# Expert token rows that carry their slot name as a 257th column, and an earlier clip in the second layer's feed-forward

## What was changed

- XN_ROWS has a 257th column; a row that POOL scatters brings its name with it, 1028 bytes in place of 1024. `slots_in` becomes three tensors of 257 columns, one per expert layer. Both choices of a token are scattered from the same row, so the column holds the first choices' names for the first 8 scatters and is overwritten with the second choices' by DVE: DVE waits, at the end of `route`, until the first 8 have landed, and POOL waits for DVE before the ninth.
- The scatters of names and their read-back are gone. Names now come with the fetched rows; `keep_names` casts them on DVE. Blocks that PE gathers have no fetched rows, so SP reads their names alone (NAMES_FIRST, 4 bytes an element).
- In l2f PE gathers block 1 too (`by_products` is 2), so only block 2 is fetched at the start.
- b2 is loaded as a full tile of 128 rows x 1 KB, into three buffers; ACT's step is a plain copy, and DVE adds b2 when it moves the result out of PSUM. `fetch_down` waits for PE's down product instead of ACT's copy, `fetch_rows` for DVE's instead of PE's step.
- Blank slots, 257 columns wide for three tensors, are written by POOL in the first attention layer: 9 rounds of a copy and 3 DMAs, each round waiting for the one before; SP's slot and name clears are gone (the four of `by_choice` stay). The buffer used for it is cleared by a DVE memset in the first block.
- In l1f the clip of group 0 stands between the statistics of group 1 and its two norm passes.
- Small scratch arrays of `route` lie in HT[0]; a load of values into XN_ALL is written in pieces of 1 KB.

```diff
+    XN_ROWS = sb("XN_rows", [P, TILES, D + 1])
+    XN_ALL, XN_NAMES = XN_ROWS[:, :, 0:D], XN_ROWS[:, :, D]
...
-            sp.dma_start(slots_in[bass.ds(t * CLEARING, CLEARING), :].rearrange("(p a) d -> p (a d)", a=4),
-                         zeros[0:CLEARING // 4, :]).then_inc(SLOTS_CLEARED, 16)
...
+    def a2_pool(pool):
...
+        for n in range(CLEARINGS):
...
+            if n:
+                pool.wait_ge(BLANKS_STORED, 48 * n)
+            nc.gpsimd.tensor_copy(blank[:, 0:rows, D], NO_NAMES[:, first:first + rows]).then_inc(S("blank named"), 1)
+            pool.wait_ge(S("blank named"), n + 1)
+            for slots_in in slots_in_of:
+                nc.gpsimd.dma_start(slots_in[0:SLOTS, :].rearrange("(p a) d -> p a d", p=P)[:, first:first + rows, :],
+                                    blank[:, 0:rows, :]).then_inc(BLANKS_STORED, 16)
...
+        by_products = 1 if capacity else 2
...
-            sp.dma_start(B2[n % 2], rows[0:1, BOTH + HB:EXPERT_ROW].rearrange("o (q p) -> p (o q)", p=P),
-                         allow_slow_non_contiguous=True).then_inc(S(f"w2 {n % 2}"), 16)
+            sp.dma_start(B2[n % 3], rows[:, BOTH + HB:EXPERT_ROW]).then_inc(S(f"w2 {n % 2}"), 16)
...
                 sp.wait_ge(SCATTERED, 16 * 2 * TILES * (turn + 1))
-                fetch_rows(sp, 1)
-                fetch_rows(sp, 2)
+                for n in range(by_products, 3):
+                    fetch_rows(sp, n)
+                for n in range(by_products):
+                    for u, (at, m) in enumerate(parts):
+                        sp.dma_start(NAMES_FIRST[0:m, n, u:u + 1], slots_in[n * size + at:n * size + at + m, D:D + 1],
+                                     allow_slow_non_contiguous=True).then_inc(S("names of slots"), 16)
...
-                        sp.wait_ge(S("slots turned"), n + 2)
+                        sp.wait_ge(S("slots here"), DC * (n + 2))
...
-                        sp.wait_ge(S("yT"), DC * (n + 1))
+                        sp.wait_ge(S("down"), DC * (n + 1))
+                        if n:
+                            sp.wait_ge(S("y"), n * n_parts)
                         fetch_down(sp, n + 2, expert)
-                    if n == 1:
-                        sp.wait_ge(NAMED, 16 * 2 * TILES * (turn + 1))
...
                 for n in range(2 * TILES):
+                    if n == TILES:
+                        pool.wait_ge(S("second names"), 1)
                     nc.gpsimd.indirect_dma_start(slots_in[:, :], bass.IndirectOffsetOnAxis(ap=SLOT_TO[:, n:n + 1], axis=0),
-                                                 XN_ALL[:, n % TILES, :], None).then_inc(SCATTERED, 16)
-                for n in (1, 2):
-                    pool.wait_ge(S(f"rows {n % 2}"), rows_loaded(n))
-                for n in range(2 * TILES):
-                    nc.gpsimd.indirect_dma_start(slot_names[:, :], bass.IndirectOffsetOnAxis(ap=SLOT_TO[:, n:n + 1], axis=0),
-                                                 CHOICE_NAMES[:, n:n + 1], None).then_inc(NAMED, 16)
-                pool.wait_ge(S("names of slots"), 16 * n_parts)
+                                                 XN_ROWS[:, n % TILES, :], None).then_inc(SCATTERED, 16)
...
-                    if n + 1 < blocks:
+                    if n + 1 < by_products:
+                        gather(n + 1)
+                    elif n + 1 < blocks:
                         turn_slots(n + 1)
...
+                    dve.wait_ge(SCATTERED, 16 * TILES * (2 * turn + 1))
+                    nc.vector.tensor_copy(XN_NAMES, CHOICE_NAMES[:, TILES:2 * TILES]).then_inc(S("second names"), 1)
...
                 def keep_slots(n):
                     dve.wait_ge(S("slots turned"), n + 1)
+                    if n >= by_products:
+                        keep_names(n, lambda u, m: ROWS[n % 2][0:m, u, D:D + 1])
...
-                        nc.vector.tensor_copy(Y[n % 2][0:m, u, :], y_at(u, m)).then_inc(S("y"), 1)
+                        nc.vector.tensor_tensor(Y[n % 2][0:m, u, :], y_at(u, m), B2[n % 3][0:m, :], ALU.add).then_inc(S("y"), 1)
...
-        norm_hidden(0)
+        in_turn(norm_hidden(0))
         scale_hidden(0)
-        norm_hidden(1)
+        second = norm_hidden(1)
+        next(second)
         clip_hidden(0)
+        in_turn(second)
         scale_hidden(1)
```

More of the change, by code:

```diff
@@ L641, in _ @@
             c.go(nc.vector.memset(W1Q[:], 0.0))
+            c.go(nc.vector.memset(W2Q[:], 0.0))
             dve.wait_ge(S("loaded"), 32)
@@ L752, in a2_load @@
             sp.dma_start(MASKS[t % 2].rearrange("p b k -> p (b k)"), stacked("mask_f", t)).then_inc(S(f"mask {t % 2}"), 16)
+    def a2_pool(pool):
+        blank = W2Q[:].rearrange("p a b -> p (a b)").bitcast(F32)[:, 0:BLANK_ROWS * (D + 1)].rearrange("p (a d) -> p a d", d=D + 1)
+        for n in range(CLEARINGS):
+            first = BLANK_ROWS * n
+            rows = min(BLANK_ROWS, SLOTS // P - first)
+            if n:
[5 more added lines that the diff above has]
+                                    blank[:, 0:rows, :]).then_inc(BLANKS_STORED, 16)
     def a2_vector(dve):
@@ L1202, in _ @@
             a2_load(sp)
+        @block.gpsimd
+        def _(pool):
+            a2_pool(pool)
         @block.vector
@@ L1246, in experts @@
         B1 = [w[:, BOTH:BOTH + HB] for w in WEIGHTS]
-        B2 = [work(DC), work(DC)]
-        ROWS, Y = [work(n_parts, D), work(n_parts, D)], [work(n_parts, D), work(n_parts, D)]
+        B2 = [work(D) for _ in range(3)]
+        ROWS, Y = [work(n_parts, D + 1), work(n_parts, D + 1)], [work(n_parts, D), work(n_parts, D)]
         SLOTS_T, YT = ([work(DC, size), work(DC, size)] for _ in range(2))
         HT = [work(HB, size), work(HB, size)]
-        ONES_AT = HT[1]
+        ONES_AT = [HT[1]] + [work(TILES, size) for _ in range(by_products - 1)]
         FETCHED = work(TILES, 2, D)
         aside = FETCHED.rearrange("p t k d -> p (t k d)")
-        LG, VALUES, TOP = work(TILES, EXPERTS), work(TILES, EXPERTS), work(TILES, 8)
-        INDEX, INDEXF = work(TILES, 8), work(TILES, 8)
-        CHOICE, RANK, WITHIN = (work(2 * TILES, EXPERTS) for _ in range(3))
-        W, KEPT, SLOT, SPILL = (work(2 * TILES) for _ in range(4))
-        BASE, BLOCKS_OF, UP_TO = work(EXPERTS), work(EXPERTS), work(EXPERTS)
-        BELOW, EXPERT_OF = work(FREE_BLOCKS, EXPERTS), work(FREE_BLOCKS)
+        SLOT, NEAREST = work(2 * TILES), work(TILES)
+        NAMES_FIRST = work(by_products, n_parts)
+        early = Work(HT[0].rearrange("p j s -> p (j s)"))
+        LG, VALUES, TOP = early(TILES, EXPERTS), early(TILES, EXPERTS), early(TILES, 8)
+        INDEX, INDEXF = early(TILES, 8), early(TILES, 8)
+        CHOICE, RANK, WITHIN = (early(2 * TILES, EXPERTS) for _ in range(3))
+        W, KEPT, SPILL = (early(2 * TILES) for _ in range(3))
+        BASE, BLOCKS_OF, UP_TO = early(EXPERTS), early(EXPERTS), early(EXPERTS)
+        BELOW, EXPERT_OF = early(FREE_BLOCKS, EXPERTS), early(FREE_BLOCKS)
+        A8, B8 = early(TILES), early(TILES)
         SLOT_TO = work(2 * TILES).bitcast(I32)
@@ L1263, in experts @@
         IOTA = YT[1][:, 0, :]
-        A8, B8, NEAREST = work(TILES), work(TILES), work(TILES)
         wide = lambda x: x.unsqueeze(2).broadcast_to([P, x.shape[1], EXPERTS])
@@ L1393, in logits, with gather @@
                             lambda i: GATE_W[:, i * EXPERTS:(i + 1) * EXPERTS], DC).then_inc(S("logits"), 1)
-                def gather_first():
+                def gather(n):
+                    if n:
+                        pe.wait_ge(S("slots here"), DC * n)
                     for t in range(TILES):
-                        pe.wait_ge(S("ones at"), t + 1)
+                        pe.wait_ge(S("ones at"), TILES * n + t + 1)
                         for q in range(DC):
-                            last = nc.tensor.matmul(TURNS5[q][:, 0:size], XN_ALL[:, t, q * P:(q + 1) * P], ONES_AT[:, t, :],
+                            last = nc.tensor.matmul(TURNS5[q][:, 0:size], XN_ALL[:, t, q * P:(q + 1) * P], ONES_AT[n][:, t, :],
                                                     start=(t == 0), stop=(t == TILES - 1))
@@ L1459, in _ @@
                     .then_inc(S("counts"), 1)
-                gather_first()
+                gather(0)
                 up(0)
@@ L1484, in keep_down @@
                         act.wait_ge(S("down"), DC * n + q + 1)
-                        nc.scalar.activation(YT[n % 2][:, q, :], DOWNS[q][:, 0:size], ACT.Identity, bias=B2[n % 2][:, q:q + 1])\
-                            .then_inc(S("yT"), 1)
+                        nc.scalar.copy(YT[n % 2][:, q, :], DOWNS[q][:, 0:size]).then_inc(S("yT"), 1)
                 for t in range(TILES):
@@ L1613, in keep_y @@
                 def keep_y(n):
+                    if n < by_products:
+                        dve.wait_ge(S("names of slots"), 16 * n_parts * by_products)
+                        keep_names(n, lambda u, m: NAMES_FIRST[0:m, n, u:u + 1])
+                        c.settle()
                     if n >= 2:
```

(11 more changed lines are left out.)

43 lines of the change are left out of this document (23 added, 20 removed).

## The program it belongs to

```python
# l0f, l2f, l3f: every token goes to its two best experts
xn = layernorm(x)
top2, weight = two_best(softmax(xn @ gate_w))          # per token: 2 experts, 2 weights
for e in range(8):
    rows = tokens_sent_to(e)                           # l0f: at most 320; l3f: at most 269; l2f: all
    y[e] = gelu(rows @ w1[e] + b1[e]) @ w2[e] + b2[e]  # 256 -> 1024 -> 256
x = x + sum(weight_k * y[choice_k])
# l1f: h = layernorm(gelu(...)), scaled per token, rounded, clipped to -128..127, times a ternary matrix, back to scale, added to x
```

## Baseline

| | us |
|---|---|
| median of 3 timed runs | 2004.26 (2000.06 to 2012.15) |
| profiled execution | 2000.88 |
| its span, first to last instruction | 1999.1 |
| PE busy in it | 1599.0 (80%) |
| DVE, ACT, POOL busy | 832.1, 645.9, 323.4 |
| idle time of L348 on expert blocks that ended with a weight load | 24.1 |
| SP's longest wait for names (l2f) | 14.0 |

### One profiled run, no edit

How to read it: one execution, slowest core, us unless ns; L and a number is a source line. 1 busy time by engine, 2 the same in 40 slices (tenths; PEclk the granted TensorE clock), 3 DMA queues, 4 the chain that set the end, 5 groups by cost and what they waited for, 6 DMA issues and landing times. The chain is left out here.

```text
span 1999.1 us, 25712 instructions
## 1 busy us (share of the span) xinstructions
PE 1599.0 (80%) x9566; PEld 1138.5 (57%) x9566; DVE 832.1 (42%) x2456; ACT 645.9 (32%) x1447; POOL 323.4 (16%) x336
## 2 busy tenths in 40 slices
PE   5999999964999398613899979956699936985994
PEld 2566777643677154402477756656699813434883
DVE  4663566645211464795466652240011145333111
ACT  2222455510232143324355543412233312311221
POOL 0000000002421174200222100006111111003411
PEclk9999799985999698855899989978899967856997
DMA  6210000005463500000100000006877530003543
GB/s 237 78 57 11 12 12 12 1 0 217 102 222 132 152 2 1 1 1 0 43 22 23 12 1 0 1 22 166 198 252 251 184 116 16 1 9 130 135 164 108
DMA packets 71687, 155.16 MB, mean 78 GB/s; under 512 B 31473, under 2 KB 49900, under 8 KB 60940
## 3 DMA queue, kind: packets, MB, share of 16 engines
q1 hardware_dynamic: 63499, 135.66, 21.8%
q0 software_dynamic: 8064, 17.86, 2.4%
HBM read 129.18 MB, written 24.31 MB: 77 GB/s over the span
## 5 line engine op out<-in xcount | busy, mean ns | idle before, releaser
L348 PE MATMUL PS<-work 128*128 128x160 f32 (+3 forms) x2368 | 457.9, 352 | 30.7 <-DMA work<-l2f_experts 24.1
L348 PEld LDWEIGHTS PS<-work 128*128 128x128 f32 (+1 forms) x2368 | 376.4, 192 | 95.9 <-DMA work<-l2f_experts 27.3
L348 PE MATMUL PS<-params,work 128*128 128x256 f32 (+1 forms) x768 | 177.6, 378 | 38.7 <-DVE X L1821 19.6
L1365 POOL DMA_INDIRECT slots_in<-XN_all,work x48 | 46.6, 970 | 843.9 <-DVE work L1601 830.1
L1502 ACT ACTIVATE work<-PS,work 128x160 f32<-128x160 f32 (+2 forms) x288 | 127.2, 444 | 167.5 <-PE PS L348 148.3
L348 PEld LDWEIGHTS PS<-params,work 128*128 128x128 f32 x768 | 134.0, 194 | 64.6 <-issue 29.5
L1618 DVE COPY work<-PS 128x256 f32<-128x256 f32 (+2 forms) x88 | 32.1, 414 | 321.3 <-PE PS L1446 321.3
L1376 POOL DMA_INDIRECT by_choice<-work x88 | 84.4, 959 | 354.9 <-DVE work L1618 268.2
L348 PE MATMUL PS<-params,XNT_all 128*128 128x512 f32 (+1 forms) x288 | 125.6, 586 | 0.7 <-ACT XNT_all L2373 0.7
L1611 DVE COPY work<-PS 128x160 f32<-128x160 f32 (+2 forms) x72 | 24.5, 382 | 178.3 <-PE PS L1409 151.1
L1485 ACT ACTIVATE work<-PS,work 128x160 f32<-128x160 f32 (+2 forms) x72 | 32.0, 444 | 205.0 <-PE PS L348 205.0
(11 more groups left out here) (389 smaller groups left out, 2510.2 us busy)
## 6 DMA issues: line engine op xcount, KB each, us to landing
work<-l2f_experts SPq DMA_DIRECT2D x40, 1024.0 KB, 7.1
work<-l0f_experts SPq DMA_DIRECT2D x16, 1024.0 KB, 10.6
work<-l3f_experts SPq DMA_DIRECT2D x16, 1024.0 KB, 6.1
work<-ctxT SPq DMA_DIRECT2D x18, 512.0 KB, 5.0
work<-by_choice SPq DMA_DIRECT2D x24, 256.0 KB, 5.0
work<-slots_in SPq DMA_DIRECT2D x47, 128.0 KB, 6.9
params<-params_a SPq DMA_DIRECT2D x1, 5696.0 KB, 21.8
params<-params_e SPq DMA_DIRECT2D x4, 1088.5 KB, 7.9
```

The costliest lines, as they stand in the source:

```text
L348: last = nc.tensor.matmul(out_, lhsT(i), rhs(i), start=(first and i == 0), stop=(last_ and i == n - 1))
L1365: nc.gpsimd.indirect_dma_start(slots_in[:, :], bass.IndirectOffsetOnAxis(ap=SLOT_TO[:, n:n + 1], axis=0), XN_ALL[:, n % TILES, :], None).t ...
```

## On the chip

The kernel now needs 1.3% less time.

The changed kernel takes 1980.18 us (median of 4 runs, 1977.79 to 1982.29). Run against the kernel before, which took 2007.97 in that comparison (median of 4, 2000.06 to 2012.15), it takes 0.9866 of its time, 95% interval 0.9827 to 0.9904. The forecast was 1982. The profiled execution has a span of 1975.9 us, 23.2 less than before.

A forecast was written before the change was run, and what follows sets the result against it. PE, the engine with the most to do, was taken as the bound, so only gaps between its matmuls could move. Terms summed to -19.8, from a profiled 2000.9 to 1981.1; adding a quarter of 3.4 gave 1982, range 1970 to 2004.

The forecast's parts named there:

- The l2f gap: PE's 16.21 us wait for weights ahead of l2f's block 3 falls to 1.1 (-15.1); half-clock window behind it recovers (-2.1).
- The start of l2f: DVE's wait for the first 8 row scatters delays l2f's first blocks, partly hidden by the second gather: +1.5 us.
- The starts of l0f and l3f: Later ninth scatter and extra casts of names lengthen PE's wait for block 1 in both layers: +4.9 us together.
- The later stalls: Eight weight stalls of about 1 us in l2f's later blocks shrink through the new b2 and earlier fetch_down: -6 us.
- l1f, -3.5: In l1f, clips moved ahead of two norm passes let PE's tile 2 product start 3.6 us earlier: -3.5 us.
- Blanks, +0.5: POOL's blank-slot DMAs beside the first attention layer share the DMA engines with context loads: +0.5 us, 0 to +2.
- Odd rows as bad as names: Rival: row scatters of 1028 bytes slow l2f's first weights as names did; 2008, at half that 1995; chance 0.11.
- Another cause for the gap: Rival: SP's order or the read-back of names delayed w1 in l2f; half the gap stays, 1990; chance 0.08.
- Two pieces per scatter: Rival: POOL writes 1028-byte rows as two pieces, up to 1.26 us more per scatter, +60, 2042; chance 0.07.
- Blanks against the context: Rival: blank rows stretch first-layer context loads from 3.8 to over 15 us; +30 and up, 2012 or later; chance 0.04.

The follow-up runs named there:

- the first experiment: Changed kernel with the 16 scatters of 4-byte names issued again per expert layer, to a tensor nobody reads; 2007.9 us, ratio 1.001 to the kernel before.
- the wide rows: Changed kernel with rows of 320 columns in DRAM, all scattered (1280 bytes, on multiples of 256 bytes), 257 fetched; 1981.1 us, one run.

## Afterwards

### Why the prediction was right, and where its sizes were off

- *The l2f gap, -15.1 and -2.1.* Right: blocks 2 to 5 take 17.8 us less. That the scatters of names were the cause is shown by the first experiment, and the window that ran at 0.51 now runs at 1.00. By the Trainium skill (DMA: Bandwidth & Descriptors, Specifications) a transfer under 512 bytes is done as a read-modify-write; the runs agree so far, as rows of 1028 bytes bring the same names at no such price (249 GB/s) and ahead of block 3 nothing is left of the 16.21, where I had left 1.1; a read-modify-write they do not show.
- *The start of l2f, +1.5.* It measured +0.3. The landing was mis-sized: DVE's wait ended at 1365.86, not 1363.3, so `keep_slots(0)` came 17.2 after the cast, not 14.5. It was made good by the gather of block 1, which I gave the 6.58 of the first gather: it ran at full clock in 4.51. `up(1)` began 2.9 later than before, forecast 2.0, but ran at full clock too, 4.58 against 7.30. I had also misread when block 2 is wanted: not 12 us into `up(1)` and `down(0)`, but right behind the 32 matmuls of `up(1)`, 4.4 us in, as its turn stands there. PE did not wait for its rows there (SP fetched them at 1377.70, the turn began at 1382.56), but where POOL copies the names it does, 8.03 us.
- *The starts of l0f and l3f, +4.9.* +2.8 and +2.4, together 5.2, with the spread named above. Sharper is the turn of block 1 after the cast, 28.0 and 27.1 us against 25.8 and 25.2 before: about 2 us in each, forecast 2.2. The ninth scatter came 3.1 us after the eighth in both, forecast 3.4. PE's wait for block 1 did not grow to 6 and 8 us as I had said it would, since `keep_slots(0)` and with it `up(0)` came later as well; the end of the wait moved as forecast.
- *The later stalls, -6.* The term most mis-sized: -2.8 over blocks 5 to 19, though PE's waits for weights in the later blocks fell from 7.9 to 3.9. I had subtracted single delays from each stall (eight times 0.78 is 6.2, not the 6.3 that I wrote). The stalls were set by w1 and b1 standing behind w2 and b2, and the change leaves that order; taking it away gave 5.9 more.
- *l1f, -3.5.* It measured -3.5, by the mechanism named: PE's tile 2 waits 7.44 us for X.
- *Blanks, +0.5.* Nothing to be seen; the context lands as before, and PE is as far at 254 us as it was.
- *The rivals.* Odd rows as bad as names: excluded by the DMA rate in the start of l2f, where w1 of block 1 landed after 10.6 us (10.2 before), and by the wide rows. The page of the Trainium skill that I had cited for it tells what an unaligned start costs a read; these rows are written. Another cause for the gap: excluded by the names scattered again. Two pieces per scatter: each issue still takes 0.96 us, and each step 1.26. Blanks against the context: excluded by the landing of 4.0 us.

The terms on stages sum to -20.3 in the forecast and -18.4 in the profile; the sum also came out near since the errors of the start and of the later stalls have opposite signs. That the time came within 2 us of 1982 is in part luck: the forecast took 19.8 us off a profiled 2000.9 and added 0.85, while the ratio says 27 us of 2008 and the two spans 23.2, of which the stages explain 18.4.

### What to carry to other kernels

Price small scattered writes by what they do to the loads beside them, and let small data ride in rows that are moved anyway. When two loads share a queue, issue first what is needed first: that order was worth 5.9 us here, as much as a slow read of b2 (4.9). A wait put ahead of work on a shared engine should be weighed by what stands behind it, and is often avoided by carrying enough data to do without.
